# A transformer kernel: the down product turned to token by feature, and slots of their own for attention, scan and weight splits

### What does this kernel compute?

```python
x = x + wkv(w, u, layernorm(x), ctx)        # a scan over the 128 positions, per feature
x = x + moe(layernorm(x))                   # below
x = x + attention(layernorm(x), ctx, ctx)   # 8 heads; 16 positions are a head's channels
x = x + ball(layernorm(x) @ weight * scale) # tanh of the row's norm, clipped at 0.99

def moe(x):                                 # x: 2048 tokens by 256
    scores = softmax(x @ gate_w.T)          # 16 experts, the best 6 are kept and renormalized
    out = sum(combine[:, e] * swiglu(x, w13[e], w2[e]) for e in range(16))   # inner size 176
    return out + swiglu(x, sw13, sw2)       # a shared expert, inner size 352

def swiglu(x, w13, w2):
    g, u = split(x @ w13.T, 2)
    return silu(g) * u @ w2.T
```

### Which lines change?

The down product makes h stationary and streams the weights: per batch of 128 tokens three matmuls of 256 columns, summed token by feature, two batches to a bank. VectorE scales the banks and adds them to the residual in one instruction, two slots earlier than before; ScalarE's copies, TensorE's transposes and their buffer are gone. Each batch's attention, each block's scan and each weight tile's split gets a slot of its own from a list, in place of a first slot and a step. The plans of the scan and of attention move by some slots, and the block before the last gets a plan of its own. The second half of the first block's scan works in buffers that stand empty then (those of the routing weights, of th, h and pr) in place of the other half of the scan's own. The order of MoE and the rest within a slot changes on ScalarE and GpSimd, and later blocks load x eight slots later.

```diff
 def half_steps(at):
-    return dict(top=(at, at + 1, at + 2, at + 3), keep=at + 5, take=at + 6, own=at + 7, keep_exp=at + 6, take_exp=at + 7, clamp=at + 9,
-                own_exp=at + 9, den=at + 9, take_v=at + 9, now_v=at + 11, num=at + 12, y_sum=at + 14, den_sum=at + 14,
-                inverse=(at + 15, at + 16, at + 17, at + 18), y=at + 19, y_turn=at + 21)
+    return dict(top=(at, at + 1, at + 3, at + 3), keep=at + 5, take=at + 5, own=at + 7, keep_exp=at + 7,
+                take_exp=at + 7, clamp=at + 9, own_exp=at + 9, den=at + 9, take_v=at + 9, now_v=at + 11, num=at + 12,
+                y_sum=at + 14, den_sum=at + 15, inverse=(at + 15, at + 17, at + 18, at + 19), y=at + 20,
+                y_turn=at + 22)
...
-WKV_PLAN = wkv_plan(0, (9, 20), (12, 25), 48, (59, 62), 65, 69, 74)
-WKV_FIRST = wkv_plan(0, (9, 13), (11, 14), 37, (45, 47), 51, 55, 59)
-WKV_OFFSET = -70
-ATTN_OFFSET = 8
-ATTN_FIRST_GAP, ATTN_GAP, ATTN_LATE_GAP, ATTN_LAST_GAP = 24, 17, 17, 12
-FIRST_LAST = STARTS[-1]
+WKV_PLAN = wkv_plan(0, (9, 24), (12, 25), 48, (59, 63), 65, 69, 74)
+WKV_FIRST = wkv_plan(0, (9, 17), (14, 17), 40, (48, 49), 54, 57, 62)
+FIRST_SLOT = -59
+WKV_SLOTS = (FIRST_SLOT, 4, 80, 155, 230)
+ATTN_SLOTS = (83, 99, 158, 174, 192, 209, 232, 251, 267, 290, 307, 325, 348, 359, 382, 393)
+FIRST_LATE, FIRST_LAST = STARTS[-2], STARTS[-1]
...
-PLAN = plan_of(8, 2.0, 1, 5, 1.5, 4, 2, 1, 4, 11, 8)
-LAST_PLAN = plan_of(11, 1.25, 1, 9, 1.0, 4, 3, 1, 6, 8, 24)
+PLAN = plan_of(8, 2.0, 1, 5, 1.5, 4, 4, 1, 4, 11, 9)
+LATE_PLAN = plan_of(8, 1.5, 1, 8, 1.5, 4, 2, 1, 5, 7, 8)
+LAST_PLAN = plan_of(11, 1.0, 1, 6, 1.0, 3, 2, 6, 11, 8, 24)
 PLAN_END = 6
-K_LOAD, K_HIGH, K_LOW, K_OUT, K_IN = -14, -12, -11, -10, -7
+K_LOAD, K_HIGH, K_LOW, K_OUT, K_IN = -15, -12, -11, -10, -7
...
-SPLIT_START, SPLIT_STEP = -25, 3.5
+SPLIT_SLOTS = (-21, -19, -18, -16, -15, -14, -7, -4, -3, 1, 10, 14, 15, 18, 19, 25, 29, 35, 41, 42, 46, 47, 50, 52, 58)
 def split_tiles(slot):
-    return [j for j in range(TILES) if SPLIT_START + int(SPLIT_STEP * j) == slot]
-MOE_FIRST = dict(pe=(0, 1, 2), dve=(1, 2), act=(0, 1, 2), pool=(0, 2))
-FIRST_SLOT = -58
-X_LEAD = 17
+    return [j for j in range(TILES) if SPLIT_SLOTS[j] == slot]
+MOE_FIRST = dict(pe=(0, 1, 2), dve=(1, 2), act=(0, 1), pool=(1,))
+X_LEAD = 9
...
 def wkv_start(n):
-    return SLOTS * n + WKV_OFFSET if n else FIRST_SLOT
+    return WKV_SLOTS[n]
 def attn_plan(m):
-    return LAST_PLAN if m >= FIRST_LAST else PLAN
+    return LAST_PLAN if m >= FIRST_LAST else PLAN if m < FIRST_LATE else LATE_PLAN
 def attn_start(m):
-    n = BLOCK_OF[m]
-    gap = {BLOCKS - 1: ATTN_LAST_GAP, BLOCKS - 2: ATTN_LATE_GAP, 0: ATTN_FIRST_GAP}.get(n, ATTN_GAP)
-    return SLOTS * (n + 1) + ATTN_OFFSET + gap * (m - STARTS[n])
+    return ATTN_SLOTS[m]
...
         def wkv_buffers(n, h):
-            own = slice(SIZES[0] * h, SIZES[0] * (h + 1)) if n == 0 else slice(0, SIZES[n])
-            return tuple(t[:, own, :] for t in (top, num_s, den_s, keep, take, now, take_v, now_v))
+            nb = SIZES[n]
+            if (n, h) != (0, 1):
+                return tuple(t[:, 0:nb, :] for t in (top, num_s, den_s, keep, take, now, take_v, now_v))
+            early = [t[:, 0:nb * (POS + 1)].rearrange("p (b t) -> p b t", t=POS + 1) for t in (*cb, th, hb[0], pr[0])]
+            own, own_v = (t[:, 0:nb * POS].rearrange("p (b t) -> p b t", t=POS) for t in (hb[1], pr[1]))
+            return (*early[0:5], own, early[5], own_v)
...
-                n = slot // SLOTS - 1
-                if 0 <= n < BLOCKS and slot % SLOTS == 3 * LAG - 1:
-                    act.wait_ge(y_done, TILES * (n + 1))
-                    if n >= 1:
-                        act.wait_ge(y_turned, n)
-                    for c in range(HALF):
-                        tok = SIZES[n] * POS
-                        nc.scalar.activation(ysb[:, c, 0:tok], y_ps[c][:, 0:tok], ACT.Copy,
-                                             scale=1.0 / (H_SCALE * W_SCALE)).then_inc(y_copied, 1)
...
-                if 0 <= n < BLOCKS and slot % SLOTS == 3 * LAG + 1:
-                    dve.wait_ge(y_turned, n + 1)
-                    for c in range(SIZES[n] // 2):
-                        part = res[n][:, 2 * c:2 * c + 2, :]
-                        ins = nc.vector.tensor_tensor(part, part, y_ps[c][:, :].rearrange("p (b f) -> p b f", b=2), ALU.add)
+                if 0 <= n < BLOCKS and slot % SLOTS == 3 * LAG - 1:
+                    dve.wait_ge(y_done, TILES * (n + 1))
+                    for c in range(HALF):
+                        nb = min(2, SIZES[n] - 2 * c)
+                        if nb > 0:
+                            part = res[n][:, 2 * c:2 * c + nb, :]
+                            ins = nc.vector.scalar_tensor_tensor(part, y_ps[c][:, 0:nb * FEAT].rearrange("p (b f) -> p b f", b=nb),
+                                                                 1.0 / (H_SCALE * W_SCALE), part, ALU.mult, ALU.add)
                     ins.then_inc(y_added, 1)
                     dve.wait_ge(y_added, n + 1)
...
-                for c in range(HALF):
-                    cols = slice(c * P, (c + 1) * P)
-                    nc.tensor.matmul(y_ps[c][:, 0:tok], w_hi[:, 2, j, cols], h_hi[t % (LAG + 1)][:, 0:tok], start=(j == 0), stop=False)
-                    nc.tensor.matmul(y_ps[c][:, 0:tok], w_lo[:, 2, j, cols], h_hi[t % (LAG + 1)][:, 0:tok], start=False, stop=False)
-                    ins = nc.tensor.matmul(y_ps[c][:, 0:tok], w_hi[:, 2, j, cols], h_lo[t % (LAG + 1)][:, 0:tok], start=False,
-                                           stop=(j == TILES - 1))
+                for b in range(SIZES[n]):
+                    rows_hi = h_hi[t % (LAG + 1)][:, b * P:(b + 1) * P]
+                    rows_lo = h_lo[t % (LAG + 1)][:, b * P:(b + 1) * P]
+                    dst = y_ps[b // 2][:, (b % 2) * FEAT:(b % 2 + 1) * FEAT]
+                    nc.tensor.matmul(dst, rows_hi, w_hi[:, 2, j, :], start=(j == 0 and b % 2 == 0), stop=False, skip_group_check=True)
+                    nc.tensor.matmul(dst, rows_hi, w_lo[:, 2, j, :], start=False, stop=False, skip_group_check=True)
+                    ins = nc.tensor.matmul(dst, rows_lo, w_hi[:, 2, j, :], start=False, stop=(j == TILES - 1), skip_group_check=True)
                 ins.then_inc(y_done, 1)
...
-                b = slot // SLOTS - 1
-                if 0 <= b < BLOCKS and slot % SLOTS == 3 * LAG + 1:
-                    pe.wait_ge(y_copied, 2 * (b + 1))
-                    for bb in range(SIZES[b]):
-                        for c in range(HALF):
-                            col = (bb % 2) * FEAT + c * P
-                            ins = nc.tensor.transpose(y_ps[bb // 2][:, col:col + P], ysb[:, c, bb * P:(bb + 1) * P], eye_sb[:, :])
-                    ins.then_inc(y_turned, 1)
```

More of the change, by code:

```diff
@@ L243, in build @@
         arena = sb("arena", [P, 10 * FEAT])
-        ysb = arena[:, 0:HALF * TOK].rearrange("p (h t) -> p h t", h=HALF)
         kn = [arena[:, (4 + i) * FEAT:(5 + i) * FEAT] for i in range(2)]
@@ L403, in build @@
         y_done = sem("y_done")
-        y_copied = sem("y_copied")
-        y_turned = sem("y_turned")
         y_added = sem("y_added")
@@ L442, in build @@
         N_CONSTS = 2
-        N_SET = 15
+        N_SET = 19
         block = ctx.enter_context(nc.Block())
@@ L581, in _ @@
                 nc.gpsimd.memset(state[:, :, 0:1], value).then_inc(consts_set, 1)
+            early = wkv_buffers(0, 1)
+            for state, value in ((early[0], NEG), (early[3], 0.0), (early[4], 0.0), (early[6], 0.0)):
+                nc.gpsimd.memset(state[:, :, 0:1], value).then_inc(consts_set, 1)
             nc.gpsimd.memset(probs[:, :, EXPERTS:EXPERTS + 2], 3.0).then_inc(consts_set, 1)
```

### What does the profiler show before the change?

How to read it: one execution, slowest core, us unless ns; L and a number is a source line. 1 busy time by engine, 2 the same in 40 slices (tenths; PEclk the granted TensorE clock), 3 DMA queues, 4 the chain that set the end, 5 groups by cost and what they waited for, 6 DMA issues and landing times.

```text
span 718.0 us, 13706 instructions
## 1 busy us (share of the span) xinstructions
PE 577.6 (80%) x4570; PEld 338.4 (47%) x4570; DVE 538.7 (75%) x1218; ACT 401.7 (56%) x804; POOL 430.3 (60%) x457
## 2 busy tenths in 40 slices
PE   0256568999889999988999999889987878885674
PEld 0135346544444544434555545445556656653342
DVE  7665997768997576999968677898686767565644
ACT  3567456353644634446576575555676556676281
POOL 3477878445864534659565476585674656676251
PEclk9999899999999999999999999999999999986555
DMA  6364314231313223231321132323202332212000
GB/s 209 114 178 126 105 51 111 57 94 55 100 44 93 50 64 97 72 104 40 104 78 49 40 105 70 107 56 93 71 27 65 83 78 75 65 49 60 27 11 15
DMA packets 61430, 55.51 MB, mean 77 GB/s; under 512 B 8544, under 2 KB 49536, under 8 KB 61360
## 3 DMA queue, kind: packets, MB, share of 16 engines
q1 hardware_dynamic: 61360, 54.64, 26.3%
HBM read 48.12 MB, written 6.49 MB: 76 GB/s over the span
## 4 chain that ended last, share of the span: by engine, by line
PE 40%; DVE 23%; issue 13%; POOL 9%; ACT 9%; DMA 4%; SPq 2%; POOLq 0%; ACTq 0%; DVEq 0%
PE gate_ps L1126 11%; PE up_ps L1126 8%; POOL pr_lo L633 4%; PE y_ps L1146 3%; PE y_ps L1147 3%; PE y_ps L1148 3%; PE av_ps L1231 3%; DVE gate_ps L866 2%; DMA cb<-c_scratch 2%; DVE th L873 2%; PE score_ps L1195 2%; PE misc_ps L1250 2%; DVE mx L911 2%; PE score_ps L1210 2%; ACT pr L753 2%
## 5 line engine op out<-in xcount | busy, mean ns | idle before, releaser
L633 POOL TENSOR_TENSOR pr_lo<-pr,pr_hi 128x512 f16<-128x512 f32 x120 | 141.4, 1181 | 53.5 <-ACT pr_hi L758 51.4
L698 ACT ACTIVATE th<-gate_ps 128x512 f32<-128x512 f32 (+1 forms) x125 | 63.5, 508 | 171.4 <-PE gate_ps L1126 145.8
L598 POOL TENSOR_TENSOR h_lo<-hb,h_hi 128x512 f16<-128x512 f32 (+1 forms) x125 | 123.2, 986 | 36.7 <-ACT h_hi L706 36.4
L1126 PE MATMUL gate_ps<-xT_hi,w_hi 128*128 128x512 f16 (+1 forms) x250 | 85.7, 343 | 23.5 <-DVE th L873 22.7
L911 DVE TENSOR_REDUCE mx<-score_ps 128x2 f32<-128x512 f32 x112 | 76.8, 686 | 36.3 <-PE score_ps L1195 35.8
L1146 PE MATMUL y_ps<-h_hi,w_hi 128*128 128x512 f16 (+1 forms) x250 | 85.0, 340 | 14.9 <-POOL h_lo L598 9.9
L866 DVE SCALAR_TENSOR_TENSOR gate_ps<-th,gate_ps 128x512 f32<-128x512 f32 (+1 forms) x110 | 63.7, 579 | 42.6 <-ACT th L698 42.0
L753 ACT ACTIVATE pr<-score_ps 128x512 f32<-128x512 f32 x128 | 75.3, 588 | 26.6 <-PE score_ps L1210 22.3
L1126 PE MATMUL up_ps<-xT_hi,w_hi 128*128 128x512 f16 (+1 forms) x250 | 85.4, 342 | 5.2 <-DVE hb L885 5.2
L1126 PE MATMUL gate_ps<-xT_hi,w_lo 128*128 128x512 f16 (+1 forms) x250 | 85.6, 342 | 0.0
L1126 PE MATMUL gate_ps<-xT_lo,w_hi 128*128 128x512 f16 (+1 forms) x250 | 85.6, 342 | 0.0
(11 more groups left out here) (155 smaller groups left out, 1279.2 us busy)
## 6 DMA issues: line engine op xcount, KB each, us to landing
cb<-c_scratch SPq DMA_DIRECT2D x24, 256.0 KB, 3.3
qz<-experts SPq DMA_DIRECT2D x13, 384.0 KB, 3.6
arena<-experts SPq DMA_DIRECT2D x12, 384.0 KB, 3.4
cb<-c_scratch SPq DMA_DIRECT2D x28, 128.0 KB, 3.0
ks<-k_scratch SPq DMA_DIRECT2D x96, 32.0 KB, 1.9
qz<-q_scratch SPq DMA_DIRECT2D x96, 32.0 KB, 1.9
cb<-c_scratch SPq DMA_DIRECT2D x12, 224.0 KB, 3.2
cb<-c_scratch SPq DMA_DIRECT2D x12, 192.0 KB, 2.9
```

Source lines behind the costliest of these rows:

```text
L598: nc.gpsimd.tensor_tensor(h_lo[t % (LAG + 1)][:, 0:tok], hb[t % 2][:, 0:tok], h_hi[t % (LAG + 1)][:, 0:tok], ALU.subtract).then_inc(h_lo_r ...
L633: nc.gpsimd.tensor_tensor(pr_lo[(8 * m + e) % 3][:, :], pr[e % 2][:, :], pr_hi[e % 4][:, :], ALU.subtract).then_inc(pr_lo_ready, 1)
L1126: ins = nc.tensor.matmul(bank_ap[:, 0:tok], wt[:, gu, j, k * P:(k + 1) * P], xt[i][:, k, 0:tok], start=(k == 0 and wt is w_hi and xt is xT ...
```

### How fast was the old version?

| | |
|---|---|
| Time, median of 3 runs | 720.42 us (719.62 to 722.89) |
| The profiled execution | 719.82 us, span 718.0 us |
| Mean granted clock of TensorE | 0.943 |
| PE (TensorE matmuls) | 577.6 us busy, 80% |
| PEld (weight loads, beside PE) | 338.4 us, 47% |
| DVE (VectorE) | 538.7 us, 75% |
| ACT (ScalarE) | 401.7 us, 56% |
| POOL (GpSimd) | 430.3 us, 60% |

### What did the forecast say?

The prediction took TensorE to bound the middle of the run, with waits only at the ends. From 720.4 us it subtracted 7.5 (turn) and 7 (new slots), giving 706; it forecast 705 us, between 690 and 718.

### Did it help?

Run time went down by 2.3%.

The changed kernel takes 703.71 us (701.17 to 706.79), against 720.02 for the kernel before beside it: ratio 0.9771, 95% interval 0.9749 to 0.9793. The profiled execution took 706.79 us, its span 705.0; it is the longest of the four, so that the two profiles differ by 13.0 us where the medians differ by 16.3.

A forecast was written before the change was run, and what follows sets the result against it.

The forecast's parts named there:

- The turned product costs TensorE nothing by itself: Down product: twelve matmuls of 256 columns (0.11 us each) replace six of 512 (0.22 us) per tile, second weight load hidden.
- Without the turning back, 7 to 8 us go: Block ends: 32 transposes go, about 3.6 us, plus 4 us of the 4.8 us wait for the vector addition.
- The new slots give back a quarter of the idle time at the two ends, 7 us: TensorE idles 12.2 us in 80 to 120 us and 16.7 in the last 38; new slots recover a quarter, 7 us.
- TensorE sets the pace: Middle of the run: TensorE is busy 38.4 of 40 us at full clock in 480 to 520 us, waiting only at the ends.
- The tail: Last 38 us: its plan starts exponentials sooner after the shift and lets x4 wait, sharing in the 7 us gain.
- New slots put a waiting instruction ahead of ready work and end near 728 us: First block and tail: waiting instructions block ready work on in-order queues, could cost 20 us; chance of slower 0.12.

### Why the time was right and the place was not

**What the time is made of.** The kernel got 16.3 us faster, and attention's new slots and plans (attention's lists below) are the larger cause: on top of the turned down product they take off 13.6 us (714.47 to 700.86 us). The turn alone, the kernel before with nothing but its down product turned, takes off 6.4 (720.84 to 714.47 us; ratio 0.9923, 0.9899 to 0.9947). The scan's and splits' slots, the scan's other buffers and the order within a slot add nothing: without them the kernel took 700.86 us (699.92 to 702.75), with them 703.71 (701.17 to 706.79), so that the ranges overlap. Attention's slots and plans were not tried apart.

**"The turned product costs TensorE nothing by itself": right.** Its twelve matmuls of 256 columns follow each other every 0.11 us, as the six of 512 did every 0.22. The page "TensorE: Matmul & The Clock Gate" of the Trainium skill says, under "Step-by-step: what each phase is for", that the next weights load while this matmul runs; the trace agrees, as there is no gap for the second load.

**"Without the turning back, 7 to 8 us go": right at the block ends, too large for the run.** With the turn alone the tiles behind the four block ends begin 1.4, 2.4, 2.3 and 1.8 us earlier, 7.9 in all, for the transposes and the addition that had stood on the chain. Block 4 gives 1.5 us of it back, and the whole run is left with 6.4. There TensorE is not the limit (busy 93.2 of 111.3 us), and the loss stands at one tile, number 112, which takes 6.1 us against 4.4. VectorE waits there for the tile's routing weights (cb) to be loaded. The kernel before:

```profile
584.08 0.42 DVE L873 TENSOR_TENSOR th<-gate_ps,cb 128x256 f32<-128x256 f32 x1 [2.15 <-DMA cb<-c_scratch]
```

The turn alone, with the gate product of TensorE that waits for it in turn:

```profile
578.86 0.42 DVE L861 TENSOR_TENSOR th<-gate_ps,cb 128x256 f32<-128x256 f32 x1 [3.82 <-DMA cb<-c_scratch]
579.34 0.28 PE L1117 MATMUL gate_ps<-xT_hi,w_hi 128*128 128x256 f16 x1 [2.45 <-DVE th L861]
```

The tile begins 6.9 us earlier than before, but its weights are there only 5.2 us earlier. So the term was over-sized by about 1 us, for a load that the prediction did not name.

**"The new slots give back a quarter of the idle time at the two ends, 7 us": this step failed, in its place and its size.** The first stretch, to the end of block 0, is as long as before (131.4 and 131.0 us) although the scan and the splits were moved there, and the tail is 1.5 us shorter. TensorE's idle time was not free to be had: from 80 to 120 us, where the prediction counted 12.2 us of it, VectorE is busy 36.8 of the 40 us before and 35.3 after. That VectorE sets the pace of that stretch is read from these rows; no run tested it. Nor is a shorter idle time a gain by itself: the granted clock of the first part was 0.96 before and 0.92 after, the same 519 matmuls kept TensorE busy for 75.0 us in place of 68.2, and the part ended 0.4 us sooner.

The gain lies in between, where the prediction held that TensorE sets the pace. Behind the turn, attention's lists shorten block 1 by 1.1 us, block 2 by 2.6, block 3 by 2.1 and block 4 by 4.3, in profiles that differ by 10.5 us where the medians differ by 13.6. The figure for block 4 is the least certain. In four kernels with the same attention slots and plans it took 104.9, 104.9, 107.0 and 109.4 us. At one tile of it (111) TensorE waits for a load of attention (qz from q_scratch), 1.3 and 0.9 us in the first two and 2.1 and 2.7 us in the others. After that wait the others ran the tile's products at a granted clock of 0.50, the lower of the two levels, and the first two at 1.00; the tile took 4.4 us in the first two, and 7.0 and 7.5 in the others.

A TensorE that is busy 94% of blocks 1 to 3 still waits 22.6 of 393.8 us there with the turn alone, and that was left out of the estimate. The groups of TensorE's instructions show which waits (blocks 1 to 3; busy us, mean ns, then idle time before them and its releaser). The turn alone:

```profile
L1117 PE MATMUL gate_ps<-xT_hi,w_hi 128*128 128x512 f16 x150 | 56.8, 378 | 10.1 <-DVE th L861 10.1
```

With attention's lists:

```profile
L1116 PE MATMUL gate_ps<-xT_hi,w_hi 128*128 128x512 f16 x150 | 56.7, 378 | 4.9 <-DVE th L860 4.8
```

The wait of a tile's gate product for VectorE falls from 10.1 to 4.9 us; smaller waits grow by a part of it, and all idle time falls by 3.7 us, to 18.9. The other 2.0 us of the 5.7 are busy time, which the runs do not explain.

How a slot makes such a wait is seen at tile 47, which takes 7.4 us with the turn alone and 4.6 with attention's lists. ScalarE with the turn alone:

```profile
238.89 0.59 ACT L741 ACTIVATE pr<-score_ps 128x512 f32<-128x512 f32 x1
239.51 0.63 ACT L746 ACTIVATE pr_hi<-pr 128x512 f16<-128x512 f32 x1
240.05 0.58 ACT L741 ACTIVATE pr<-score_ps 128x512 f32<-128x512 f32 x1
240.66 0.63 ACT L746 ACTIVATE pr_hi<-pr 128x512 f16<-128x512 f32 x1
241.19 0.58 ACT L803 ACTIVATE xT_hi<-misc_ps 128x512 f16<-128x512 f32 x1
```

And TensorE beside and behind it:

```profile
239.67 0.64 PE L1257 MATMUL misc_ps<-eye_sb,xn 128*128 128x128 f32 x4
...
241.34 0.27 PE L1140 MATMUL y_ps<-w_hi,h_lo 128*128 128x256 f16 x1
242.55 1.13 PE L1232 MATMUL misc_ps<-ffn_sb,x4T 128*128 128x256 f32 x4 [0.94 <-DVE xT_lo L1040]
...
243.82 0.38 PE L1117 MATMUL gate_ps<-xT_hi,w_hi 128*128 128x512 f16 x1
```

Two exponentials of one batch and their splits stand ahead of the copy of the scan's bank (misc_ps), which TensorE had filled by 240.31. VectorE reads that bank after the copy (xT_lo), and another batch's last product, which needs the bank, holds TensorE's queue for 0.94 us with the next gate product behind it. With attention's lists the two batches are elsewhere. ScalarE, then TensorE:

```profile
239.66 0.62 ACT L702 ACTIVATE h_hi<-hb 128x512 f16<-128x512 f32 x1
241.27 0.60 ACT L802 ACTIVATE xT_hi<-misc_ps 128x512 f16<-128x512 f32 x1 [0.98 <-PE misc_ps L1256]
```

```profile
242.21 0.27 PE L1139 MATMUL y_ps<-w_hi,h_lo 128*128 128x256 f16 x1
242.32 0.38 PE L1116 MATMUL gate_ps<-xT_hi,w_hi 128*128 128x512 f16 x1
```

The copy finds ScalarE free, and the gate product follows the down product without a gap. Not all of the 2.8 us is won: 0.94 us of it was the wait, and the other batch's last product, 1.13 us, now runs in the next tile. Part of the work was done in tiles ahead, so that tile 45 begins 2.0 us later than with the turn alone, and tile 50 1.4 us earlier.

**The tail: it gained more than its length shows.** The prediction held that its plan would give time back, which the length (75.5 to 74.0 us) hardly shows. But attention's lists also move work there: 473 matmuls in place of 438 with the turn alone. With the old slots and plan for the last two batches those 473 take 78.3 us and the kernel 706.2; with the new ones 74.0 and 700.9. So they are worth 5.3 us of the run: in the tail the prediction had the right means, and the time went into work taken on from block 4.

**"New slots put a waiting instruction ahead of ready work and end near 728 us": did not come.** It is a real effect, since the kernel before suffered from it at tile 47, but the lists remove more of it than they add. The figure does not follow from the prediction's own terms either: a cost of 20 us on top of its 706 would be 726.

**The forecast of 705 us: partly luck.** Its sum took 7.5 us for the turn and 7 for idle time at the two ends. The turn gave 6.4, the two ends got shorter by 1.9 only, and attention's lists gave 13.6, by the profiles most of it in blocks that the prediction had left out, while the rest of the change gave nothing. An over-sized term and a gain in another place made up for each other.

### What carries over to other kernels?

An engine that is busy 94% of a stage still pays for every wait of the other 6%. On queues that run in order, such waits can come from the order between streams that share a bank or an engine, as at tile 47 here, so look for them in the middle of the run as well as at its idle ends. A stage that keeps its length may have taken on work: compare its instruction counts before saying that it gained nothing. And a saving lasts only where all else that the next work needs comes earlier too; here 7.9 us gathered at the block ends, and 1.5 went back at a load of routing weights that came too late.

### What was not expected of the hardware?

Weight loads are cheaper in a row than their durations say. Each of attention's loads of 128 by 128 is 0.10 us long in the trace, but they start every 25 ns in the changed kernel (start us, us, weight loads of TensorE):

```profile
239.22 0.10 PEld L1220 LDWEIGHTS av_ps<-v_lo,pr_hi 128*128 128x128 f16 x1
239.25 0.10 PEld L1220 LDWEIGHTS av_ps<-v_hi,pr_lo 128*128 128x128 f16 x1
239.27 0.10 PEld L1220 LDWEIGHTS av_ps<-v_hi,pr_hi 128*128 128x128 f16 x1
```

With a load of its own for each, twelve such matmuls of 17 columns take 0.29 us of the chain:

```profile
232.84 0.29 PE av_ps L1220 x12
```

That is 0.024 us for a load and its matmul, against 0.11 us for a matmul of 256 columns, so that there is room for the down product's second load. The page "TensorE: Matmul & The Clock Gate" of the Trainium skill, under "LDWEIGHTS (loading the stationary operand)", puts a load at its columns divided by 1.2 in ns, which for 128 is an estimate of 107 ns. The durations (96 ns in the median) are near that, while the distance of 25 ns is what a stream of them costs here.
